# Expert layer of a two-layer perceiver block: routing marks taken from the logits, biases put in PSUM by products, second layer by expert halves

### Which function is being tuned?

```
probs = softmax(x @ Wr + br)
topk_p, topk_e = top_k(probs, 2)
oh = one_hot(e_flat, E)
pos = take_along_axis(cumsum(oh, axis=1) - oh, e_flat)
keep = pos < cap
...
h = relu(einsum('enc,ech->enh', buf, W1) + b1[:, None, :])
y = einsum('enh,ehc->enc', h, W2) + b2[:, None, :]
...
y_tok = y_tok * (p_flat * keep)
return y_tok.reshape(B, T, K, C).sum(axis=2)
```

### What was edited?

The logits move to `T`, bank 0, and the counts to `T`, bank 1. The two picks are marked by a match-and-replace on the logits in PSUM in place of an index search and comparisons; the exponential and the normalisation come behind the marks. The diagonal of the counting matrix becomes -256 and the slot numbers are shifted by as much, so that `disp` is compared with the counts in PSUM directly. The bias of the first layer is written into the four banks of `S` by products with a repeated identity, two of them ahead of the transposes that lead to the logits and two behind the counting product, and the first layer adds to them; ScalarE reads PSUM. The second layer goes by halves of the experts, both batches in each. GpSimd fills `pick` in an idle place, and `b1` is stored as 32 rows of 128.

```diff
@@ -439,9 +436,9 @@
             e.wait_ge(sem("C_ct"), 1)
             e.activation(combT[:, :, :, :].rearrange("p b h t -> p (b h t)"), D[:, :], ACT.Copy).then_inc(sem("C_cts"), 1)
             for i in range(4):
-                e.wait_ge(sem("C_hb"), i + 1)
-                t = hid[:, 2 * i:2 * i + 2, :, :]
-                e.activation(t, t, ACT.Relu).then_inc(sem("C_h"), 1)
+                e.wait_ge(sem("C_hp"), i + 1)
+                e.activation(hid[:, 2 * i:2 * i + 2, :, :].rearrange("p e h s -> p (e h s)"), S[:, i, :],
+                             ACT.Relu).then_inc(sem("C_h"), 1)
             for b in range(B):
                 xn_transposed(3, b)
             for b in range(B):
@@ -705,58 +702,39 @@
 
             second_batch("B_", 2, meanwhile=weight_scales)
             e.wait_ge(sem("C_logits"), 1)
-            L = S[:, 2, 0:B * E].rearrange("p (b e) -> p b e", b=B)
-            link(e.tensor_reduce(lmax[:, :], L, AX.X, ALU.max))
-            e.tensor_tensor(lg[:, :, :], L, lmax[:, :].unsqueeze(2).to_broadcast([P, B, E]), ALU.subtract)\
+            L = T[:, 0, 2 * P:2 * P + B * E].rearrange("p (b e) -> p b e", b=B)
+            for b in range(B):
+                last = e.max(top[:, b, :], L[:, b, :])
+            link(last)
+            e.wait_ge(sem("C_fill"), 1)
+            link(e.tensor_copy(pick[:, :, 0:2], top[:, :, 0:2]))
+            for b in range(B):
+                last = e.match_replace(hit[:, b, :], pick[:, b, :], L[:, b, :], TAKEN)
+            link(last)
+            e.tensor_scalar(ohb[:, :, :], hit[:, :, :], TAKEN, None, ALU.is_equal).then_inc(sem("C_oh"), 1)
+            e.tensor_tensor(lg[:, :, :], L, top[:, :, 0:1].to_broadcast([P, B, E]), ALU.subtract)\
                 .then_inc(sem("C_lg"), 1)
-            e.wait_ge(sem("C_exp"), 1)
-
-            for b in range(B):
-                last = e.max(top[:, b, :], lg[:, b, :])
-            link(last)
-            for b in range(B):
-                last = e.max_index(topi[:, b, :], top[:, b, :], lg[:, b, :])
-            link(last)
-            e.tensor_copy(topf[:, :, :], topi[:, :, 0:2])
-            link(e.tensor_reduce(lsum[:, :], lg[:, :, :], AX.X, ALU.add))
-            ex = part(const, CONST, "expert")
-            for b in range(B):
-                e.tensor_scalar(oh1[:, b, :], ex, topf[:, b, 0:1], None, ALU.is_equal)
-            link(e.reciprocal(lmax[:, :], lsum[:, :]))
-            for b in range(B):
-                e.scalar_tensor_tensor(ohb[:, b, :], ex, topf[:, b, 1:2], oh1[:, b, :], ALU.is_equal, ALU.add)\
-                    .then_inc(sem("C_oh"), 1)
-            e.tensor_tensor(prob[:, :, :], lg[:, :, :], lmax[:, :].unsqueeze(2).to_broadcast([P, B, E]), ALU.mult)
-            for b in range(B):
-                last = e.scalar_tensor_tensor(oh[:, b, :], ex, topf[:, b, 1:2], oh1[:, b, :], ALU.is_equal, ALU.add)
-            link(last)
-
-            e.tensor_scalar(far[:, :, :], oh[:, :, :], 1.0, -2.0 * P, ALU.subtract, ALU.mult)
-            link(e.tensor_tensor(gates[:, :, :], oh[:, :, :], prob[:, :, :], ALU.mult))
-            e.wait_ge(sem("C_cnt"), 1)
-
-            link(e.tensor_tensor(place[:, :, :], S[:, 3, 0:B * E].rearrange("p (b e) -> p b e", b=B), far[:, :, :], ALU.add))
 
             def over_slots(t, b):
                 return t[:, b, :].unsqueeze(2).to_broadcast([P, E, SLOTS])
 
+            place = T[:, 1, 2 * P:2 * P + B * E].rearrange("p (b e) -> p b e", b=B)
+            e.wait_ge(sem("C_cnt"), 1)
             for b in range(B):
                 e.tensor_tensor(disp[:, b * E:(b + 1) * E, :], over_slots(place, b),
                                 part(const, CONST, "slot").unsqueeze(1).to_broadcast([P, E, SLOTS]), ALU.is_equal)\
                     .then_inc(sem("C_disp"), 1)
+            e.wait_ge(sem("C_exp"), 1)
+            e.tensor_tensor(gates[:, :, :], ohb[:, :, :], lg[:, :, :], ALU.mult).then_inc(sem("C_gate"), 1)
+            link(e.tensor_reduce(lsum[:, :], lg[:, :, :], AX.X, ALU.add))
+            link(e.reciprocal(rlsum[:, :], lsum[:, :]))
+            e.wait_ge(sem("C_gate"), 1)
             e.wait_ge(sem("C_disp"), B)
             for b in range(B):
-                e.tensor_tensor(comb[:, b * E:(b + 1) * E, :], disp[:, b * E:(b + 1) * E, :], over_slots(gates, b), ALU.mult)\
-                    .then_inc(sem("C_comb"), 1)
+                e.scalar_tensor_tensor(comb[:, b * E:(b + 1) * E, :], disp[:, b * E:(b + 1) * E, :], rlsum[:, b:b + 1],
+                                       over_slots(gates, b), ALU.mult, ALU.mult).then_inc(sem("C_comb"), 1)
             keys_of_D()
             decay_vector()
-            b1 = part(moe, MOE, "b1")
-            for i in range(4):
-                e.wait_ge(sem("C_hp"), i + 1)
-                e.tensor_tensor(hid[:, 2 * i:2 * i + 2, :, :].rearrange("p e h s -> p (e h) s"),
-                                S[:, i, :].rearrange("p (q s) -> p q s", q=2 * HC),
-                                b1[:, 2 * HC * i:2 * HC * (i + 1)].unsqueeze(2).to_broadcast([P, 2 * HC, B * SLOTS]),
-                                ALU.add).then_inc(sem("C_hb"), 1)
             for b in range(B):
                 e.wait_ge(sem("C_y"), b + 1)
                 e.tensor_tensor(ysb[:, b, :, :].rearrange("p h c -> p (h c)"), (O, D)[b][:, 0:2 * P],
@@ -1088,11 +1066,21 @@
 
 
             e.wait_ge(sem("moe_in"), 16)
+
+            def hidden_bias(i):
+
+                mm(S[:, i, :].rearrange("p (q s) -> p q s", q=2 * HC), part(moe, MOE, "b1")[0:E * HC],
+                   ident[0:E * HC, 2 * HC * i:2 * HC * (i + 1)].unsqueeze(2).to_broadcast([E * HC, 2 * HC, B * SLOTS]),
+                   stop=False)
+
+            hidden_bias(2)
+            hidden_bias(3)
             for b in range(B):
                 norm_t(2, b)
+                at = slice(2 * P + b * E, 2 * P + (b + 1) * E)
                 e.wait_ge(sem("xnT"), 2 * B + b + 1)
-                mm(S[:, 2, b * E:(b + 1) * E], tile(xnT, b), part(moe, MOE, "wr"), stop=False)
-                last = mm(S[:, 2, b * E:(b + 1) * E], ones[0:1, :], part(rows, ROWS, "br"), start=False)
+                mm(T[:, 0, at], tile(xnT, b), part(moe, MOE, "wr"), stop=False)
+                last = mm(T[:, 0, at], ones[0:1, :], part(rows, ROWS, "br"), start=False)
             last.then_inc(sem("C_logits"), 1)
 
             e.wait_ge(sem("attn_in"), 48)
@@ -1101,9 +1089,11 @@
             for t in range(B * NS):
                 last = mm(D[:, t * P:(t + 1) * P], ctxS[:, t, :], part(cross, CROSS, "wv"))
             last.then_inc(sem("D_v"), 1)
-            e.wait_ge(sem("C_oh"), B)
-            mm(S[:, 3, 0:B * E], part(constb, CONSTB, "before"), ohb[:, :, :].rearrange("p b e -> p (b e)"))\
+            e.wait_ge(sem("C_oh"), 1)
+            mm(T[:, 1, 2 * P:2 * P + B * E], part(constb, CONSTB, "before"), ohb[:, :, :].rearrange("p b e -> p (b e)"))\
                 .then_inc(sem("C_cnt"), 1)
+            hidden_bias(0)
+            hidden_bias(1)
             for b in range(B):
                 e.wait_ge(sem("C_disp"), b + 1)
                 mm(T[:, b, 0:E * SLOTS], xn[:, b, :], disp[:, b * E:(b + 1) * E, :].rearrange("p e s -> p (e s)"))\
@@ -1122,23 +1112,23 @@
                 for k in range(2 * HC):
                     ex, hc = 2 * i + k // HC, k % HC
                     last = mm(S[:, i, k * B * SLOTS:(k + 1) * B * SLOTS], w1[:, ex, hc * P:(hc + 1) * P],
-                              buf[:, ex, :, :].rearrange("p b s -> p (b s)"))
+                              buf[:, ex, :, :].rearrange("p b s -> p (b s)"), start=False)
                 last.then_inc(sem("C_hp"), 1)
             e.wait_ge(sem("D_kb"), B * NS)
             e.wait_ge(sem("C_cts"), 1)
-            for b in range(B):
-                for h in range(2):
-                    if b == 0:
-                        e.wait_ge(sem("C_h"), 2 * h + 2)
-                        e.wait_ge(sem("w2_in"), 32)
+            e.wait_ge(sem("w2_in"), 32)
+            for h in range(2):
+                e.wait_ge(sem("C_h"), 2 * h + 2)
+                for b in range(B):
                     for hc in range(HC):
                         for j in range(4):
                             ex = 4 * h + j
                             last = e.matmul((O, D)[b][32 * j:32 * j + 32, h * P:(h + 1) * P],
                                             hid[:, ex, hc, b * SLOTS:(b + 1) * SLOTS], w2[:, ex * HC + hc, :],
-                                            start=(hc == 0), stop=(hc == HC - 1), tile_position=(0, 32 * j),
+                                            start=(hc == 0 and h == 0), stop=(hc == HC - 1), tile_position=(0, 32 * j),
                                             skip_group_check=True)
-                last.then_inc(sem("C_y"), 1)
+                    if h:
+                        last.then_inc(sem("C_y"), 1)
             for b in range(B):
                 e.wait_ge(sem("C_ys"), b + 1)
                 for h in range(2):
@@ -1273,17 +1263,16 @@
     r = np.arange(P)
```

(23 more changed lines are left out.)

### What does the profiler show before the change?

One profiled execution on the slowest core, in us unless ns is written; L12 is line 12 of the kernel. 1 busy time (PEld: TensorE's weight loads), 2 busy tenths in 40 slices (PEclk: granted clock), 3 DMA queues, 4 the chain that ended last, 5 costly groups with the idle time before them and its releaser, 6 DMA issues.

```text
span 167.3 us, 2756 instructions
## 1 busy us (share of the span) xinstructions
PE 134.7 (81%) x965; PEld 83.4 (50%) x965; DVE 105.8 (63%) x266; ACT 74.4 (44%) x292; POOL 57.6 (34%) x70
## 2 busy tenths in 40 slices
PE   6969698986799898699885859999949779995413
PEld 2634444664264656599843325454436537672112
DVE  0679985357997363997260797878761044477692
ACT  3065999215699651224105168676663004100301
POOL 8800756210275419999111033333370010001000
PEclk9999999999999998589999999999987999999555
DMA  4999970000000000000000000000000000000001
GB/s 170 347 419 412 423 261 2 0 0 0 0 4 0 2 4 0 0 0 4 4 0 0 0 4 0 0 4 0 0 0 4 6 2 0 0 0 0 4 0 31
DMA packets 3227, 8.81 MB, mean 53 GB/s; under 512 B 357, under 2 KB 1545, under 8 KB 2954
## 3 DMA queue, kind: packets, MB, share of 16 engines
q1 hardware_dynamic: 3066, 8.25, 12.8%
q10 hardware_dynamic: 144, 0.35, 0.6%
HBM read 8.47 MB, written 0.13 MB: 51 GB/s over the span
## 4 chain that ended last, share of the span: by engine, by line
PE 52%; DVE 26%; POOL 7%; ACT 5%; issue 4%; DMA 2%; POOLq 0%; SPq 0%; DVEq 0%
PE S L929 29%; PE T L978 8%; POOL PR L304 6%; DVE PR L536 6%; PE T L929 5%; DVE MX L532 4%; DMA first<-in_first 2%; PE O L995 2%; DVE MX L530 2%; PE D L995 2%; PE D L929 2%; PE O L929 1%; ACT QZ L352 1%; DVE xn L518 1%; ACT xnT L386 1%
## 5 line engine op out<-in xcount | busy, mean ns | idle before, releaser
L304 POOL TENSOR_TENSOR PR<-PR,RSUM 128x512 f32<-128x512 f32 x24 | 29.0, 1209 | 49.9 <-DVE RSUM L551 49.9
L362 ACT ACTIVATE PR<-PR 128x128 f32<-128x128 f32 (+1 forms) x96 | 31.8, 336 | 11.3 <-DVE PR L536 11.2
L978 PE MATMUL T<-const,PR 128*128 128x128 f32 x128 | 20.1, 293 | 8.4 <-POOL PR L304 8.4
L978 PEld LDWEIGHTS T<-const,PR 128*128 128x128 f32 x128 | 14.8, 147 | 18.8 <-POOL PR L304 16.7
L371 ACT ACTIVATE PT<-T 128x512 f32<-128x512 f32 x32 | 18.2, 591 | 10.4 <-PE T L978 10.4
L536 DVE TENSOR_TENSOR PR<-S,MX 128x512 f32<-128x512 f32 (+1 forms) x24 | 20.9, 869 | 0.8
L929 PE MATMUL S<-onesb 128*128 128x512 bf16 x70 | 18.3, 406 | 1.3 <-POOL onesb L282 1.3
L362 ACT ACTIVATION_READ_ACCUMULATOR PR<-PR 128x1 f32 x96 | 18.3, 191 | 0.0
L929 PE MATMUL S<-KBx,QZ 128*128 128x512 f32 x32 | 16.3, 592 | 0.0
L929 PE MATMUL S<-KB,QZ 128*128 128x512 f32 x32 | 16.3, 592 | 0.0
L532 DVE TENSOR_REDUCE MX<-S 128x4 f32<-128x1024 f32 x8 | 9.8, 1222 | 8.5 <-PE S L929 8.5
(11 more groups left out here) (235 smaller groups left out, 225.7 us busy)
## 6 DMA issues: line engine op xcount, KB each, us to landing
w<-in_w SPq DMA_DIRECT2D x4, 512.0 KB, 7.7
w<-in_w SPq DMA_DIRECT2D x2, 1024.0 KB, 11.4
scanw<-in_scanw SPq DMA_DIRECT2D x1, 906.0 KB, 14.0
ffn<-in_ffn SPq DMA_DIRECT2D x1, 768.0 KB, 15.4
selfw<-in_selfw SPq DMA_DIRECT2D x1, 576.0 KB, 5.3
cross<-in_cross SPq DMA_DIRECT2D x1, 448.0 KB, 6.4
const<-in_const ACTq DMA_DIRECT2D x1, 345.5 KB, 3.3
first<-in_first SPq DMA_DIRECT2D x1, 321.0 KB, 4.0
```

The lines of the kernel that those rows point to most:

```text
L304: e.tensor_tensor(t, t, RSUM[:, i, :].unsqueeze(2).to_broadcast([P, J, P]), ALU.mult)\
L362: last = e.activation(t, t, ACT.Exp, accum_out=SUM[:, i, j:j + 1])
L978: last = e.transpose(T[:, u % 2, j * P:(j + 1) * P], PR[:, i % 4, s * J + j, :], ident)
```

### How long did it take before?

| what | us |
|---|---|
| time, median of three runs | 169.61 |
| lowest and highest of the three | 169.49, 174.69 |
| span of the profiled execution, first to last instruction | 167.3 |
| TensorE busy in the span | 134.7 (81%) |
| VectorE (DVE) busy | 105.8 (63%) |
| ScalarE (ACT) busy | 74.4 (44%) |
| mean granted TensorE clock of the span | 0.932 of full speed |

### Did it help?

Change in run time: +2.0%.

The changed kernel took 176.73 us (median of 4 executions, 171.98 to 181.22) beside 169.59 us for the kernel before, of which there are now 4 executions as well. The ratio, 1.0195 with a 95% interval of 1.0123 to 1.0268, compares only the executions at most 1.5% above the fastest of their kernel, of the changed kernel those at 171.98 and 173.37 us; the experiments come back to the other two, at 180.08 and 181.22. The profile is of the execution at 173.37 us, with a span of 171.6 us against 167.3.

What follows compares the result with a forecast made beforehand. TensorE's order was taken to bound the expert layer as much as VectorE; -0.9 us with the clock held and +0.3 with it low for a part, taken as -0.4, gave 169.2 us, range 167.7 to 171.3.

Steps and rivals of the forecast that it cites:

- The two bias products ahead of the transposes: Before the logits' transposes: new TensorE work without a gap, making logits, keys, values and counts some 1.9 us later.
- The marks gain little ahead of the counts: Ahead of the counting product: marks about 1 us earlier gain little, as keys and values hold TensorE until 67.86 us.
- The step that failed: Before the first layer: bias products keep TensorE busy; layer 0.2 us earlier with clock held, 1 us later if partly low.
- the two behind the counting product fill a wait: Between counts and gather: two later bias products, 1.9 us at full clock, fill the gather's 1.47 us wait for VectorE.
- The case named as the strongest against: Counts to gather: clock falls, later bias products take 3.7 us, first layer about 3 us late; 171.9 us, no own chance.
- Behind the first layer: From the end of the first layer to the last `y`: the stretch falls from 4.2 us to about 3.5.
- Taking the addition off the path: Behind the first layer: the last bias addition, 0.70 us, goes off the path.

### Why was the prediction wrong?

- **Outcome.** The forecast was 169.2 us, within 2% of the kernel before. The changed kernel's median was 176.73 us, and 177.9 and 179.58 us when it was run again. The main cause is the products that write the bias into PSUM. Without them, and without a bias, the kernel took 168.03 us (fastest 167.77), with the bias added by VectorE as before the change 168.79 us (fastest 166.14), both beside 173.22 us (fastest 168.99) for the kernel before on the same chip.
- **The two bias products ahead of the transposes: the size was right.** The forecast put 1.9 us of new TensorE work ahead of the transposes that lead to the logits, with no wait to fill. The first transpose moved from 62.46 to 64.45 us.
- **The marks gain little ahead of the counts: right as far as TensorE's order goes.** The marks need 1.2 us after the logits now, and VectorE then waited 2.45 us for the counting product, which stands behind the keys and values. With the bias back on VectorE the gather started 0.78 us earlier than before, at 68.76 in place of 69.54 us: behind the counts VectorE has only the comparison left to do.
- **The step that failed: that the bias products keep TensorE busy and so hold the clock, or lose it for a part only.** By it the first layer was to start 0.2 us early to about 1 us late, and the likeliest case was 0.4 us faster in all. In the profiled execution of 173.37 us the first layer started 3.0 us late (75.45 against 72.46): the two bias products ahead of the transposes did not hold the clock, which fell at 65.5 us, 1.0 us after they ended, and was back at 72.3, after 6.8 us as in the kernel before. That the two behind the counting product fill a wait was right: in a kernel without the first two they took 1.91 us at full clock and cost 0.55. The longer executions lost more. In one of 181.97 us of the changed kernel TensorE was busy for all of 68.6 to 93.1 us, at a granted clock of 0.50 from end to end: the two later bias products took 3.71 us, the gather 2.00, and the first layer 13.55 in place of 7.29. The bias products have 32 rows. With all 128 rows in the same products, the rest unchanged and on the same chip, the median was 171.09 us against 179.58, and none of 12 executions took more than 171.87 us, where nine of 13 took 175 or more. This comparison shows that the rows decide how often the long executions come. It shows no difference between the shorter ones, which lay 0.6% and 0.7% above the kernel before. The profiles point to the first two products: four had their first low stretch at 40.4 to 41.2 us, and the clock then stayed full over the expert layer in the two kernels without these products, and was low from 67.7 and 68.5 us on, for 23.9 and 27.3 us, in the two with them.
- **What stays open.** What inside the chip tells 32 rows from 128 is not shown, nor what keeps the clock low once it has fallen: with the first two bias products alone it stayed at 0.50 from 67.7 to 91.6 us, and no bias product ran in that time. Long executions are not this kernel's alone either: without any bias product one of four took 174.56 us, the others at most 168.23, and it was not profiled.
- **The case named as the strongest against was real, and too small.** It had the clock fall as before, the two later bias products at half clock and the first layer 3 us late, 171.9 us in all. In the execution of 173.37 us the delay of 3.0 us had another split, so that the size agrees is luck: 1.9 us for the first two bias products, 1.7 us for logits and keys at half clock, and 0.6 us back between counts and first layer. In an execution of 176.15 us the two later products did take 3.71 us, and the first layer started 5.5 us late, at 78.00. That the first layer itself, 64 short products, can run at half clock throughout was not thought of. It costs 13.55 - 7.29 = 6.3 us in the execution of 181.97 us, the one near 180 us that was profiled.
- **Behind the first layer: the size was right, its reason half wrong.** The stretch from the end of the first layer to the end of the second fell from 4.26 to 3.63 us, forecast 3.5. Taking the addition off the path had no part in it: with the addition put back on VectorE the stretch was 3.63 us again. The order by halves does it alone, as 1.88 us of products on the first half of the experts cover the last addition and maximum, which took 0.70 and 0.64 us in the kernel before.
- **Not part of the sum.** Of the 4.3 us between the two profiles, 1.9 lie behind the expert layer, where the clock was low at other places (92.8 to 96.2 us, which the profile before does not have). A profile without any bias product had such a stretch too, from 88.5 to 91.9 us. So the cost in the shorter executions, 2.0% in the first comparison and 0.7% in the later one on one chip, is partly where those stretches fall.

The Trainium skill ("TensorE: Matmul & The Clock Gate", section "What's actually happening") says that the gate's activity window is free-running and does not reset when a kernel starts. The traces are in line with it: the first low stretch began anywhere from 40.4 to 90.1 us of the span over the ten profiles taken here, and the one around the expert layer at 65.5, 65.8 and 68.5 us in three profiles of the same changed kernel.

### What carries over to other kernels?

A product that is to fill a gap and hold TensorE's clock has to be tried for that: look at the granted clock behind it, over several executions, rather than at its busy time. Work that moves to TensorE to relieve another engine should first be shown to sit on the path at all; here an addition of 0.7 us was already covered by the new order of the second layer, and its replacement cost more. Where times scatter by some per cent, compare profiles whose stretches of low clock begin at the same place, and count how many executions are long, before a difference is put down to the code.

### What was not expected of the hardware?

- TensorE at 100% busy by the profile for 24.5 us (68.6 to 93.1) with a granted clock of 0.50, in the execution of 181.97 us. The Trainium skill ("TensorE: Matmul & The Clock Gate", section "What's actually happening") says that the monitor sets the ratio "based on how busy the PE has been recently"; with busy as the profile's rows count it, this trace does not agree, and the measurement decides.
- The first layer's products, 128x64 float32 with a weight load each, did not bring the clock back either: it stayed at 0.50 through all 64 records, 76.2 to 89.9 us in the kernel with only the two bias products ahead of the transposes.
- The two bias products ahead of the transposes, at full clock, took 1.91 us with 32 rows (62.54 to 64.45) and 1.71 us with 128 (62.46 to 64.17), up to the next product. The extra 0.2 us lies at the two ends: the four records started at 62.54, 63.07, 63.50 and 63.93 us with 32 rows and at 62.46, 62.89, 63.32 and 63.74 with 128. Between them one followed the other after 0.43 us in both. The Trainium skill ("TensorE: Matmul & The Clock Gate", section "Why this matters for your kernels") has a single product of 32 rows take the same time as one of 128, and inside the pair the trace agrees.
